# Attention in a two-layer decoder: TensorE's scores and maxima in column groups of 32, single key tiles, causal squares cleared after the exponential

## The edit

In all four attentions each matmul of the scores, of the maxima and of the bias bands is split into four, one for each column group of 32 stationary columns, with the same moving data. The default of `group` goes from 2 to 1, which concerns a1a and x1a. TensorE's heads are written out instead of looped (but for the branch of the additive mask that is not taken here). In a1a the matmul that adds the causal square to the scores is gone: GpSimd sets the upper half of each diagonal 128x128 square to zero after the exponential, and the product with V waits for it. The bias row of a1a's output projection is added on GpSimd in 16 pieces during head 14 instead of at once before head 0.

```diff
@@ -576,7 +576,7 @@
 
 def attention(nc, tag, nk, mode, q_dram, k_dram, v_sb, o_tok, ident, flip=None, bands=None,
               band_dram=None, band_rows=None, key_row=None, mask_of=None, mask_flag=None, neg_eye=None,
-              ident_bf=None, group=2, early=(), blank=None, scan=None, plus=None, beside=(), lent=None):
+              ident_bf=None, group=1, early=(), blank=None, scan=None, plus=None, beside=(), lent=None):
 
 
 
@@ -752,6 +752,7 @@
         row_sb = m.sem("row_sb")
         o_kept = m.sem("o_kept")
         denoms = m.sem("denoms")
+        masked = m.sem("masked")
 
         n_consts = 3 + 4 * (mode == "row") + 2 * (mode == "rel") + 2 * (mode == "tri")
 
@@ -848,8 +849,10 @@
                     at_least(pe, emptied, free)
                     w = hi - lo
                     for n, i in enumerate([at] if kind == "keys" else at):
-                        last = pe.matmul(bank[:, n * w:(n + 1) * w], q_max[b][0:rows_m, i * P:(i + 1) * P],
-                                         k_max[b][0:rows_m, lo:hi], start=True, stop=True, skip_group_check=True)
+                        for j in range(0, P, 32):
+                            last = pe.matmul(bank[j:j + 32, n * w:(n + 1) * w],
+                                             q_max[b][0:rows_m, i * P + j:i * P + j + 32], k_max[b][0:rows_m, lo:hi],
+                                             start=True, stop=True, skip_group_check=True, tile_position=(0, j))
                         if general:
                             last = pe.matmul(bank[:, n * w:(n + 1) * w], neg_eye[:, :], mask_of(i)[:, lo:hi],
                                              start=False, stop=True, skip_group_check=True)
@@ -861,19 +864,19 @@
                     base = lo // BANK * BANK
                     rows = rows_of(kt)
                     at_least(pe, expd, h * NC + drained_by(n, b))
-                    last = pe.matmul(bank[0:rows, lo - base:hi - base], k_exp[b][0:rows_e, kt * P:kt * P + rows],
-                                     q_exp[b][0:rows_e, lo:hi], start=True, stop=True)
+                    for j in range(0, rows, 32):
+                        to = min(j + 32, rows)
+                        last = pe.matmul(bank[j:to, lo - base:hi - base], k_exp[b][0:rows_e, kt * P + j:kt * P + to],
+                                         q_exp[b][0:rows_e, lo:hi], start=True, stop=True, tile_position=(0, j))
                     if mode == "rel":
                         end = min((kt + 2) * P, T)
                         if lo < end:
                             x0, x1 = max(lo, kt * P), min(hi, end)
                             for t in range(PARTS):
-                                last = pe.matmul(bank[0:rows, x0 - base:x1 - base], flip[:, :],
-                                                 band_e[b][:, t, x0 - kt * P:x1 - kt * P], start=False,
-                                                 stop=True, skip_group_check=True)
-                    if mode == "tri" and lo == kt * P:
-                        last = pe.matmul(bank[0:rows, lo - base:lo - base + P], flip[:, :], bands[:, 0, :],
-                                         start=False, stop=True, skip_group_check=True)
+                                for j in range(0, rows, 32):
+                                    last = pe.matmul(bank[j:j + 32, x0 - base:x1 - base], flip[:, j:j + 32],
+                                                     band_e[b][:, t, x0 - kt * P:x1 - kt * P], start=False,
+                                                     stop=True, skip_group_check=True, tile_position=(0, j))
                     if general:
                         for x in range(lo // P, hi // P):
                             last = pe.matmul(bank[0:rows, x * P - base:(x + 1) * P - base],
@@ -884,6 +887,8 @@
                 def times_v(g, h, b):
                     kts = GROUPS[g]
                     pe.wait_ge(expd, h * NC + FIRST_OF[kts[-1] + 1])
+                    if mode == "tri":
+                        pe.wait_ge(masked, h * NT + kts[-1] + 1)
                     if g == 0:
                         pe.wait_ge(v_in, h + 1)
                         at_least(pe, o_kept, h)
@@ -915,6 +920,7 @@
                     last.then_inc(filled, 1)
 
                 def everything(general):
+
                     for slot in range(NU + split):
                         u, g = (slot, 0) if slot < NU else (slot - NU, 1)
                         unit(u, slot, freed_by(slot, 0), ring[bank_of(slot, 0)], g, 0, general)
@@ -943,7 +949,11 @@
                                     turn_max(h + 1, free, bank)
                                 n += 1
 
-                    per_head(steps)(pe)
+                    if general:
+                        per_head(steps)(pe)
+                    else:
+                        for h in range(H):
+                            steps(pe, h, h // 2, h % 2)
                     times_v(NG - 1, H - 1, 1)
                     turn_out(H - 1, freed_by(START[H], H - 1), ring[bank_of(START[H], H - 1)])
 
@@ -1127,18 +1137,43 @@
                     pool.tensor_tensor(max_bf[:, 2 * NT:3 * NT], max_rest[:, :], max_bf[:, NT:2 * NT],
                                        ALU.subtract).then_inc(cut, 1)
 
+                def mask_diagonal(kt, h, b):
+
+                    square = probs[(b * NG + kt // group) % 2][kt % group][:, kt * P:(kt + 1) * P]
+                    pool.wait_ge(expd, h * NC + FIRST_OF[kt] + 1)
+                    pool.sem_inc(passed, 1)
+                    pool.affine_select(square, square, [[1, P]], ALU.is_ge, 0.0, base=0,
+                                       channel_multiplier=-1).then_inc(masked, 1)
+                    if known(h, b) == H - 2 and plus is not None:
+                        plus_tile(kt)
+
                 copy_v(0, 0)
                 split_max(0)
-                if plus is not None:
+                if plus is not None and mode != "tri":
                     to, what, sem, value = plus
                     pool.wait_ge(sem, value)
                     pool.tensor_tensor(to[:, :, :], to[:, :, :], what[:, :].unsqueeze(1).broadcast_to([P, NT, D]),
                                        ALU.add).then_inc(plus_added, 1)
 
+                def plus_tile(t):
+                    to, what, sem, value = plus
+                    pool.wait_ge(sem, value)
+                    pool.tensor_tensor(to[:, t, :], to[:, t, :], what[:, :], ALU.add).then_inc(plus_added, 1)
+
                 def body(pool, h, pair, b):
+                    if mode == "tri":
+                        for kt in range(3):
+                            mask_diagonal(kt, h, b)
                     if known(h) + 1 < H:
                         copy_v(h + 1, 1 - b)
+                    if mode == "tri":
+                        for kt in range(3, SWITCH + 1):
+                            mask_diagonal(kt, h, b)
+                    if known(h) + 1 < H:
                         split_max(h + 1)
+                    if mode == "tri":
+                        for kt in range(SWITCH + 1, KT):
+                            mask_diagonal(kt, h, b)
 
                 per_head(body)(pool)
 
```

## What the kernel has to compute

```python
# L0 self: bias by distance, causal      (tag a0a, mode "rel")
scores = einsum('bhid,bhjd->bhij', q, k) + rel[:, clip(i - j, 0, 128)]
attn = softmax(where(causal, scores, -inf))
# L0 cross: additive mask, here all zero (tag x0a, mode "mask")
attn = softmax(einsum(...) / sqrt(16) + mask * -1e9)
# L1 self: causal only                   (tag a1a, mode "tri")
attn = softmax(where(causal, einsum(...) * scale, -inf))
# L1 cross: padding mask over the keys   (tag x1a, mode "row")
attn = softmax(where(padding_mask, einsum(...), -inf))
out = einsum('bhij,bhjd->bhid', attn, v)
```

## The kernel as it stood

| | |
|---|---|
| median of 3 runs | 3450.7 us (3448.02 to 3451.04) |
| profiled execution, time | 3441.19 us |
| profiled execution, span | 3439.0 us, 57592 instructions |
| PE busy | 2884.3 us (84%), 16958 matmuls |
| DVE busy | 2254.1 us (66%) |
| ACT busy | 1889.7 us (55%) |
| POOL busy | 286.6 us (8%) |
| mean granted TensorE clock | 0.903 |

### Profiler output for the unedited kernel

How to read it: one execution, slowest core, us unless ns; L and a number is a source line. 1 busy time by engine, 2 the same in 40 slices (tenths; PEclk the granted TensorE clock), 3 DMA queues, 4 the chain that set the end, 5 groups by cost and what they waited for, 6 DMA issues and landing times. The chain is left out here.

```text
span 3439.0 us, 57592 instructions
## 1 busy us (share of the span) xinstructions
PE 2884.3 (84%) x16958; PEld 1230.9 (36%) x16958; DVE 2254.1 (66%) x4445; ACT 1889.7 (55%) x3628; POOL 286.6 (8%) x520
## 2 busy tenths in 40 slices
PE   6899999969999999573479999986399999997581
PEld 3244444422333332331343444443123333333471
DVE  3777777558888885337648777726688888871112
ACT  5366666535777777346335666653437777775110
POOL 2000000011000000003111000000210000000103
PEclk9799999978999999786788999998669999999695
DMA  3352222121111110100033212100221111100341
GB/s 115 93 167 60 55 56 56 72 76 34 34 49 33 33 48 10 42 0 0 10 92 91 56 51 51 46 10 0 70 66 51 33 33 49 33 25 1 110 156 52
DMA packets 120193, 182.48 MB, mean 53 GB/s; under 512 B 32341, under 2 KB 89590, under 8 KB 120074
## 3 DMA queue, kind: packets, MB, share of 16 engines
q1 hardware_dynamic: 114250, 161.57, 16.6%
q10 hardware_dynamic: 4288, 15.21, 1.3%
q0 software_dynamic: 1536, 4.20, 0.4%
HBM read 147.83 MB, written 32.24 MB: 52 GB/s over the span
## 5 line engine op out<-in xcount | busy, mean ns | idle before, releaser
L979 ACT ACTIVATE x1a_probs<-x1a_scores 128x512 f32<-128x512 f32 (+1 forms) x832 | 424.4, 617 | 225.9 <-PE x1a_scores L864 225.9
L979 ACT ACTIVATE x0a_probs<-x0a_scores 128x512 f32<-128x512 f32 (+1 forms) x832 | 438.7, 599 | 197.1 <-PE x0a_scores L864 196.5
L1033 DVE TENSOR_REDUCE x1a_max_part<-x1a_ring 128x1 f32<-128x512 f32 x768 | 476.7, 683 | 86.3 <-PE x1a_ring L851 81.7
L1033 DVE TENSOR_REDUCE x0a_max_part<-x0a_ring 128x1 f32<-128x512 f32 x768 | 483.0, 684 | 73.9 <-PE x0a_ring L851 71.2
L979 ACT ACTIVATE c_mask<-a0a_scores 128x512 f32<-128x512 f32 (+3 forms) x640 | 321.2, 535 | 236.3 <-PE a0a_scores L871 147.7
L979 ACT ACTIVATE a1a_probs<-a1a_scores 128x512 f32<-128x512 f32 (+3 forms) x640 | 298.2, 542 | 199.3 <-PE a1a_scores L864 112.5
L851 PE MATMUL x1a_ring<-x1a_k_max,x1a_q_max 97*128 97x512 bf16 (+1 forms) x1024 | 322.4, 350 | 33.8 <-DMA x1a_k_max<-kx_parts 33.2
L851 PE MATMUL x0a_ring<-x0a_k_max,x0a_q_max 96*128 96x512 bf16 (+1 forms) x1024 | 323.0, 351 | 18.5 <-DMA x0a_k_max<-kx_parts 17.9
L864 PE MATMUL x1a_scores<-x1a_q_exp,x1a_k_exp 100*128 100x512 bf16 (+1 forms) x832 | 312.9, 384 | 19.0 <-ACT x1a_probs L979 9.2
L864 PE MATMUL x0a_scores<-x0a_q_exp,x0a_k_exp 99*128 99x512 bf16 (+1 forms) x832 | 310.3, 384 | 9.0 <-DMA x0a_q_exp<-x0a_max_row 4.5
L1033 DVE TENSOR_REDUCE a0a_max_part<-a0a_ring 128x1 f32<-128x512 f32 (+3 forms) x384 | 216.7, 587 | 72.5 <-PE a0a_ring L851 70.8
(11 more groups left out here) (354 smaller groups left out, 3702.4 us busy)
## 6 DMA issues: line engine op xcount, KB each, us to landing
e1x_w<-in_L_ffn_W_dram SPq DMA_DIRECT2D x16, 1024.0 KB, 8.2
c_mask<-in_mask_1x1xSxS_ff_dram ACTq DMA_DIRECT2D x4, 3202.0 KB, 20.5
q_parts<-a_parts SPq DMA_DIRECT2D x48, 128.0 KB, 1.8
k_parts<-a_parts SPq DMA_DIRECT2D x48, 128.0 KB, 1.8
a0a_q_max<-q_parts SPq DMA_DIRECT2D x16, 192.0 KB, 2.9
a0a_q_max<-q_parts SPq DMA_DIRECT2D x48, 64.0 KB, 2.7
a0a_k_max<-k_parts SPq DMA_DIRECT2D x16, 192.0 KB, 3.1
a0a_k_max<-k_parts SPq DMA_DIRECT2D x48, 64.0 KB, 2.8
```

The source lines that it names most:

```text
L979: act.activation(probs[(b * NG + g) % 2][kt - kts[0]][0:rows, lo:hi], scores[score_bank(n, b)][0:rows, lo - base:hi - base], ACT.Exp).then ...
L1033: dve.tensor_reduce(max_part[:, at, c:c + 1], bank[:, 0:w], op=ALU.max, axis=AX.X).then_inc(emptied, 1)
```

## A guess before measuring

TensorE was taken as the bound in all four attentions. Of 162 us (layout changes 148, masks 14) some 95 remain after short-piece losses; fewer stalls may add 15: 3450.7 - 110 = about 3340 us, between 3245 and 3425.

## On the chip

Change in run time: -5.1%.

The kernel after takes 3272.89 us (median of 4 runs, 3271.97 to 3279.53) against 3449.45 us before: a ratio of 0.9492, 95% interval 0.9476 to 0.9509, or 177 us less. The prediction was 3340 us, between 3245 and 3425.

A forecast was written before the change was run, and what follows sets the result against it.

The forecast's parts named there:

- changes of layout: TensorE, all four attentions: moving scores and maxima into the product with V's column groups removes layout changes, saving 148 us.
- masks: 2nd causal attention: the masks' 256 matmuls of 128 columns leave TensorE, giving 14 us.
- short pieces: Short units in column groups: the fourfold count of loads and matmuls may be the limit, losing 49 and perhaps 20 us.
- single key tiles: Product with V: with everything in the same column groups, single key tiles cost nothing.
- 0.21 us for going and coming back: TensorE around the product with V: one change of layout and back costs some 0.21 us.
- 704 pairs of changes: Four attentions: 256 + 208 + 128 + 112 = 704 pairs of layout changes taken away, 148 us.
- Groups run side by side: Scores and maxima on TensorE: column groups should run side by side, so 512 columns still cost 0.22 us.
- 31 ns: Short units: seven loads and matmuls of 65 columns take 0.22 us, 31 ns a pair; 28 pairs up to 0.87 us.
- 128 such units: Both cross attentions: 128 short units of 28 pairs, at an assumed 0.6 us, lose 49 us.
- The bias bands and causal short ends: Bias bands and short ends of the causal attentions lose perhaps 20 us to the fourfold count of instructions.
- fewer stalls: 2nd causal attention, with 18 us of idle TensorE: fewer stalls may add 15 us.
- Clearing squares on GpSimd: 2nd causal attention: GpSimd is nearly idle and should clear squares in time; the masks' matmuls give 14 us.

## Looking back

### Why the prediction was right in direction and too small

The forecast was 3340 us, 110 us less than before; measured were 3272.9 us, 177 us less. The mechanism held, but most terms of the sum were off, in both directions: changes of layout and masks were priced too high, short pieces far too high as a loss, single key tiles too low as a gain. That the time still lies in the forecast's range is in part luck.

- *Changing TensorE between the full array and column groups costs time, and the change removes that.* Right, and the main cause. With everything else of the change kept but scores, maxima and bands back on the full array the kernel takes 3432.6 us, so the groups are worth 160 us. That it is the change of layout and not the groups shows in a kernel with grouped scores and full-array maxima: 3765.7 us, with starts 0.31 to 0.34 us apart instead of 0.22. Differences between three kernels with 252, 1852 and 4912 changes give 0.100 to 0.109 us a change, as the forecast's 0.21 us for going and coming back had it. The Trainium skill's page "TensorEngine Tiling (Array Packing)", Tiling Modes, says that a change of tiling mode drains TensorE; these starts agree with it.
- *704 pairs of changes go, 148 us.* Right in price, wrong in number. The transposes of the maxima and of the outputs stay on the full array and now stand among grouped work: 252 changes remain. The program's order has 1404 changes before, so 1152 go, and at 0.100 to 0.109 us they are worth 115 to 126 us.
- *Groups run side by side, 512 columns still cost 0.22 us.* Right: 0.22 us before and after.
- *Short pieces lose 69 us, because four times as many loads and matmuls may be limited by their number.* This is the term that failed most. 28 pairs of a load and a matmul of 65 columns take 0.22 us, as long as 7 did: 7.9 ns a pair, with four groups at once. The 31 ns that the forecast read from the 7 pairs were thus not the time of issuing a pair but nearly that of 65 columns, 28 ns at 0.22 us for 512. The forecast also counted 128 such units; there are 96, a third of them with only two query tiles. For them, 49 of the 69 us, the loss is nought. The bias bands and causal short ends, the other 20, were not measured apart: the 1st causal attention gained 42 us, where the 447 changes that go there are worth 45 to 49, so little was lost to them.
- *Single key tiles cost nothing, and fewer stalls may add 15 us.* Mis-sized: back at groups of two tiles the kernel takes 3312.4 us, so single tiles are worth 39 us, about 25 in the 2nd cross attention and 12 in the 2nd causal one. With two tiles at once ScalarE and TensorE wait for each other longer: in the 2nd cross attention ScalarE waits 139.5 us for scores behind the first, with single tiles 101.1. That fits the 2nd cross attention having taken as long before, with 112 products with V, as the first with 208; with single tiles on the full array it has 96 products more and is no longer (587.9 us against 589.3).
- *Clearing squares on GpSimd frees 14 us of TensorE and is done in time.* It takes some 7 us of busy time off TensorE and gains no time: with the square added by TensorE again the kernel takes 3263.0 us, a ratio of 0.9481 against 0.9492 with overlapping intervals. With the clearing on GpSimd the weight loads of the product with V wait 41.5 us for ScalarE, without it 15.3.
- *The loop.* The forecast gave the written-out heads no price. By themselves they are worth nothing (with the full array and written-out heads the first two attentions take 518.4 and 589.4 us, as before), but the groups' gain hangs on them: the whole change with the loop put back takes 3408.8 us, 136 us more. Each of the five returns of the loop in an attention then leaves TensorE idle for about 3 to 4 us, and after it the granted clock falls (0.87 and 0.96 in the two stretches of 20 us) and matmuls run at half speed for a while; in the 1st cross attention that is 3.3 + 3.4 us a return, the second of them an estimate from the clock. The kernel before has no such stop. The groups alone, with the loop and groups of two tiles kept, made the kernel 0.3% slower, 3452.1 us; 3272.9 us with 136 for the loop and 39 for the groups of two come to 3448, so these two account for it.

The sum as the runs have it: 1152 changes at 0.100 to 0.109 us and 39 us for single tiles are 154 to 165 of the 177 us. The remaining 12 to 23 us were not taken apart. The kernel before took 3441.3 and 3439.7 us beside the experiments, 8 to 10 us less than beside the kernel after, so part of them can lie between the sets of runs; and in the 2nd causal attention, which gained 44 us, 191 fewer changes and single tiles explain 31 to 33 of these.

The stop at the return points to instruction fetching, but that was not isolated. The queue of the instructions moved 1.05 MB before, with the loop; 2.18 MB with the heads written out and the full array; 4.92 MB in the kernel after; and 5.69 MB with the loop put back in it, more than for the longer written-out program, so the body is read again at the returns. The Trainium skill's page "Runtime: NRT & Kernel Launch", Instruction fetch mechanics, says that a taken branch whose target lies outside the current window of two pages forces a DMA fetch, and that TensorE's instruction memory holds 2048 instructions. As an estimate from this page, two pages of its 256 instructions would not hold the loop's body before either (two heads, about 440 loads and 440 matmuls in the 1st cross attention), and that body loops without a stop; here the measurement decides. The whole 2048 would hold this body and not the one with groups, about 1,100 and 1,100; but in the 2nd causal attention the grouped body has only about 870 and 870, waits not counted, and stops for 4.0 to 4.2 us all the same. So the cause of the stop stays open. A shorter body, of one head, was not tried.

### What to carry to other kernels

If one frequent step needs column groups, put the steps beside it into the same groups: here a matmul over 128 stationary columns split into four cost no more, and each change of layout that went gave back about 0.1 us, so look in the timeline for starts that are later than the columns explain. Look at loops when instructions multiply: a body that loops without a stop may no longer do so, and here each stop of TensorE cost about as much again by the clock that fell after it. A setting that saves changes of layout (two key tiles to a group) has to be chosen again when these no longer cost anything.

### What the runs showed of the hardware that was not expected

- Loads and matmuls in four column groups: 28 pairs of 65 columns in 0.22 us, 7.9 ns a pair.
- A change between the full array and column groups of 32 costs 0.100 to 0.109 us each way, by the differences between kernels with 252, 1852 and 4912 changes.
- After a stop of 3.3 us TensorE first went on at 0.22 us for 512 columns, and only some 3 us later fell to 0.43 us, the lower of its two levels; the granted clock of the 20 us that hold the stop was 0.87, of the 20 after that 0.96.
